# A post-norm stack of attention, MLP, state space and routed experts: weighting in the last stage, the residual sum of the state space and the last routed rows

## The chip, the cores and the metric

One core of a Trainium2 chip runs the whole program. The metric is the device time of one execution in microseconds (us). TensorE does the matrix products, VectorE (DVE in the views), ScalarE (ACT) and GpSimd (POOL) the rest, and SyncE's queue (SP) issues most transfers.

## What is computed

Four sublayers follow one another on 32 sequences of 256 tokens, 128 features wide, and each result is added to its input and normalised:

```
x = layernorm(x + attention(x))                     # 16 heads, causal, with a slope per head
x = layernorm(x + gated_mlp(x))                     # four wide products, silu and two gelu
x = layernorm(x + (x + mamba(layernorm(x))))        # selective scan over 256 steps, 16 states
x = layernorm(x + experts(x))                       # 16 experts, the 4 best of each token
```

In the third line x goes in twice, so that the sum before the norm is `2 x + mamba(...)`. In the fourth, a token's four expert results are weighted by a softmax over its four largest logits and summed.

## The kernel before, in words

Every engine runs an order written out by hand; semaphores alone tie the engines together. x stays in SBUF as `x_tok`. Four stages follow one another: attention, MLP, state space with routing, experts with their combination.

**State space** (`mamba_dve`, `mamba_pe`, `mamba_pool`, `mamba_act`). A batch is one sequence. It has 8 units of work (2 halves of the inner width, 4 quads of states): ScalarE writes the decays into PSUM, GpSimd the inputs (L1996, a ring of four buffers), VectorE scans (L1544) and multiplies by c (L1554), and TensorE sums the states into `y_ps` (L906). Into the units of batch b the engines weave what belongs to batch b-1 and b+1: `gated` (L1570) multiplies the sum of one half by its gate, `out_proj` (L915) projects into `out_ps`, which shares PSUM bank 7 with the second half of `y_ps`, `residual` adds 2 x to it in place (L1575) and takes the statistics (L1579, L1582), GpSimd turns the variance into a reciprocal root (L1896, L1898), and `normalise` (L1590) writes x3. `cap_rest` (L1560) and `step_size` (L1565) make the step sizes of the next batch.

**Routing** goes by pairs of batches and is woven in too. In the even batch of a pair `sort_slots` (L1634) writes the destinations of the pair before into `pay`, GpSimd's `find_rows` (L2030) turns them into row numbers, and 16 indirect transfers a pair (`send`, L2036) scatter the rows of `pay` to `gathered` in DRAM. There is one `pay` only: SP's `fill_x` (L560, L563) fills it for a pair after every transfer of the pair before has landed.

**The end of the state space.** GpSimd makes the last reciprocal root, then issues the 16 transfers of the last pair but one, then its part of the last pair's routing, then the 16 transfers of the last pair. SP waits for the first 16, fills `pay` again, and issues the loads of the experts' weights (L584 to L589) behind that. VectorE computes the four weights of every token (`gate_k`, L1765 to L1771) and takes the first expert's weights once all are loaded.

**Experts**: 272 tiles of 128 rows, in a loop of four tiles.

**Combination** (the last stage): 16 chunks of 512 tokens. A chunk's four results per token come in one 1 MB transfer into one of two buffers `y_k` (L612). ScalarE weights the last two results (L1339), VectorE adds the first two to x by multiply-adds (`accumulate`, L1850, 8 instructions), TensorE adds the two weighted results and VectorE's sum in PSUM by products with the identity (L1062, L1064), VectorE takes the statistics (L1857, L1860), GpSimd the reciprocal root, VectorE normalises (L1867), and SP stores the chunk (L626). VectorE's order in the loop is:

```
normalise(2 * cp - 2, 0, cp)
accumulate(2 * cp, 0, cp + 1)
statistics(2 * cp - 1, 1)
normalise(2 * cp - 1, 1, cp)
accumulate(2 * cp + 1, 1, cp + 1)
statistics(2 * cp, 0)
```

Of the kernel before, what the change touches and what calls it, by code (L numbers as in the profile page):

```python
# [21 lines left out]
P = 128  # L22
# [47 lines left out]
RT = 4  # L70
# [5 lines left out]
SCALED = 2  # L76
# [32 lines left out]
def post_ln_stack(nc, t, out):  # L109
    ctx = ExitStack()  # L110
    with ctx:  # L111
# [203 lines left out]
        ones_c, tri, neg_ident = late_carve(P), late_carve(P), late_carve(P)  # L315
# [91 lines left out]
        x3y_done, k_stat, k_var = sem("mamba_residual_done"), sem("mamba_stats"), sem("mamba_var")  # L407
# [16 lines left out]
        yk_loaded = [sem(f"results_loaded{j}") for j in range(2)]  # L424
# [50 lines left out]
        def _(sp):  # L475
# [106 lines left out]
            fill_x(LAST)  # L582
# [30 lines left out]
            for j in range(2):  # L613
                load_results(j, j)
# [14 lines left out]
            load_next(1, 1)  # L629
            with sp.Fori(1, CHUNKS // 2 - 1) as cp:  # L630
                for j in range(2):
                    load_next(2 * cp + j, j)
                    store(2 * cp + j - 2, j)
            for c in range(CHUNKS - 4, CHUNKS):
                store(c, c % 2)
# [214 lines left out]
        def mamba_pe(pe):  # L850
# [467 lines left out]
        def experts_act(act):  # L1318
# [13 lines left out]
            with act.Fori(0, CHUNKS // 2) as cp:  # L1332
                for j in range(2):
                    c = 2 * cp + j
                    act.wait_ge(yk_loaded[j], 16 * (cp + 1))
                    act.wait_ge(z_full, c + 1)
                    for k in range(SCALED):
                        for i in range(TPC):
                            nc.scalar.activation(y_scaled[j][:, k, i, :], y_k[j][:, i, TOP - SCALED + k, :], ACT.Copy,  # L1339
# [199 lines left out]
        def mamba_dve(dve):  # L1539
# [88 lines left out]
            def sort_slots(r):  # L1628

                wait_apart(dve, route_step, ROUTE * r + 9)  # L1630
                if not (isinstance(r, int) and r == 0):
                    wait_apart(dve, sent, PER_PAIR * r)
                for i in range(RT):
                    last = nc.vector.max(pay[:, i, D:D + SLOTS], slot1[:, i, :])  # L1634
                last.then_inc(route_step, 1)

            def batch(b, j, r, has_prev, has_next, routes, sends):
# [7 lines left out]
                if has_prev:  # L1645
                    residual(b - 1)
# [52 lines left out]
            nc.vector.tensor_scalar(neg_ident, ident, -1.0, None, ALU.mult)  # L1699
            nc.vector.memset(reset, 0.0).then_inc(mam_zero, 1)  # L1700
# [32 lines left out]
            sort_slots(LAST)  # L1733

        def experts_dve(dve):
# [105 lines left out]
            def accumulate(c, j, load):  # L1841
                dve.wait_ge(yk_loaded[j], 16 * load)
                dve.wait_ge(z_full, c + 1)
                for k in range(KEPT):
                    for i in range(TPC):
# [4 lines left out]
                        nc.vector.scalar_tensor_tensor(z[j][:, i, :], y_k[j][:, i, k, :],  # L1850
# [19 lines left out]

            accumulate(0, 0, 1)
            accumulate(1, 1, 1)
            statistics(0, 0)
            with dve.Fori(1, CHUNKS // 2) as cp:
                normalise(2 * cp - 2, 0, cp)
# [314 lines left out]
```

## Time and profile before

| | |
|---|---|
| median of 3 runs | 3335.59 us (3333.76 to 3344.41) |
| the profiled execution | 3333.85 us, of which its span is 3332.0 us |
| TensorE busy (matmul) | 2846.4 us, 85% of the span |
| VectorE busy | 2346.0 us, 70% |
| ScalarE busy | 1919.9 us, 58% |
| GpSimd busy | 1656.8 us, 50% |
| mean granted TensorE clock | 0.961 |

The span runs from the first instruction to the last. A busy share is a mean over stages with different limits, so the stages are looked at apart: state space from about 1480 to 2570 us, its end and the start of the experts to 2641, experts to 3218, combination to the end.

### The profile page before, as it was taken

To read this page: it belongs to the slowest core of one execution; us is meant where nothing else is said; L and a number is where in the kernel's file an instruction comes from. 1 tells how busy PE (TensorE), PEld (TensorE's weight loads), DVE (VectorE), ACT (ScalarE), POOL (GpSimd) and SP (SyncE) were. 2 spreads that over 40 slices of the span, in tenths; PEclk is the share of its full clock that TensorE was granted. 3 is DMA by queue.
4 is the path that set the end of the run, shared out by engine and by line. 5 is a ranking of instruction groups with operands and counts; after the bars stand their busy time and mean duration, and the time that the engine had idled before them with its cause. 6 is when DMAs were issued, how large, how long until landed. Compare 5 with 4: busy or idle time off the path is not lost. (4 is left out here: it accounts for less than half of the span.)

```text
span 3332.0 us, 64147 instructions
## 1 busy us (share of the span) xinstructions
PE 2846.4 (85%) x18106; PEld 2202.2 (66%) x18106; DVE 2346.0 (70%) x4679; ACT 1919.9 (58%) x4840; POOL 1656.8 (50%) x1454
## 2 busy tenths in 40 slices
PE   6999999999899999958888888888886399999975
PEld 4666666666588888846566665666564299999961
DVE  3666666666624234339999999999998477777767
ACT  3666666666554444437767677676774155555543
POOL 1111111111145345426788888888887444444431
PEclk9999999999999999979999999999999699999987
DMA  9333333333000000023343434334342522222236
GB/s 253 88 87 87 87 87 87 87 89 86 1 1 0 0 0 0 0 76 143 123 173 129 176 124 172 129 136 169 125 177 84 160 65 63 65 65 64 66 102 182
DMA packets 269493, 317.39 MB, mean 95 GB/s; under 512 B 31951, under 2 KB 238811, under 8 KB 261120
## 3 DMA queue, kind: packets, MB, share of 16 engines
q1 hardware_dynamic: 252544, 281.58, 27.7%
q0 software_dynamic: 16896, 35.17, 3.1%
q8 instruction: 25, 0.41, 0.1%
q14 instruction: 28, 0.23, 0.0%
HBM read 193.36 MB, written 115.97 MB: 93 GB/s over the span
## 5 line engine op out<-in xcount | busy, mean ns | idle before, releaser
L906 PE MATMUL ps<-arena,cst 128*128 128x256 f32 x2048 | 523.9, 401 | 128.7 <-DVE arena L1554 127.9
L1996 POOL TENSOR_TENSOR arena<-arena 128x1024 f32<-128x1024 f32 x256 | 602.7, 2358 | 31.8 <-DVE ps L1544 22.2
L1544 DVE TENSOR_TENSOR_SCAN ps<-ps,arena 128x1024 f32<-128x1024 f32 x256 | 585.3, 2286 | 10.3 <-ACT ps L1264 5.1
L906 PEld LDWEIGHTS ps<-arena,cst 128*128 128x128 f32 x2048 | 394.1, 198 | 242.8 <-DVE arena L1554 172.9
L1325 ACT ACTIVATE arena<-ps,arena 128x128 f32<-128x128 f32 x1088 | 310.5, 369 | 301.0 <-PE ps L1025 301.0
L2139 POOL DMA_INDIRECT results<-arena x272 | 274.9, 1011 | 314.6 <-DVE arena L1807 193.5
L1264 ACT ACTIVATE ps<-arena 128x255 f32<-128x255 f32 x1024 | 425.9, 462 | 0.8
L1096 ACT ACTIVATE arena<-ps,arena 128x128 f32<-128x128 f32 (+1 forms) x1024 | 343.6, 437 | 2.5 <-DVE arena L1380 2.5
L1025 PE MATMUL ps<-arena 128*128 128x128 f32 x2176 | 294.3, 279 | 40.5 <-DVE arena L1783 38.7
L1554 DVE TENSOR_TENSOR arena<-ps,arena 128x1024 f32<-128x1024 f32 x256 | 312.1, 1219 | 4.7 <-PE ps L906 0.2
L1380 DVE TENSOR_REDUCE arena<-ps 128x4 f32<-128x512 f32 (+1 forms) x256 | 245.0, 957 | 87.2 <-PE ps L682 80.3
L1025 PEld LDWEIGHTS ps<-arena 128*128 128x128 f32 x2176 | 265.8, 193 | 54.7 <-DVE arena L1783 54.6
L2036 POOL DMA_INDIRECT gathered<-late x256 | 258.8, 1011 | 69.1 <-issue 68.2
L1907 POOL TENSOR_TENSOR qT<-arena 128x512 fp32r<-128x512 f32 x64 | 81.2, 1269 | 419.2 <-ACT arena L1090 419.2
L1034 PE MATMUL ps<-arena 128*128 128x128 f32 x2176 | 287.8, 275 | 0.3 <-ACT arena L1325 0.3
L695 PE MATMUL ps<-cst,arena 128*128 128x128 f32 x1536 | 225.3, 283 | 52.5 <-ACT arena L1096 52.4
L1783 DVE COPY arena<-arena 128x1156 f32 x272 | 207.9, 764 | 84.3 <-issue 83.9
L1034 PEld LDWEIGHTS ps<-arena 128*128 128x128 f32 x2176 | 265.2, 192 | 0.5 <-ACT arena L1325 0.5
L1384 DVE COPY arena<-ps 128x1024 f32<-128x1024 f32 x128 | 155.8, 1217 | 134.1 <-PE ps L695 134.1
L695 PEld LDWEIGHTS ps<-cst,arena 128*128 128x128 f32 x1536 | 164.6, 142 | 110.1 <-issue 82.0
L1490 DVE SCALAR_TENSOR_TENSOR arena<-ps,arena 128x512 f32<-128x512 f32 x64 | 47.4, 750 | 254.3 <-PE ps L784 139.5
L682 PE MATMUL ps<-kT,qT 30*128 30x128 f32 (+1 forms) x1024 | 219.5, 309 | 1.6
(215 smaller groups left out, 5432.9 us busy)
## 6 DMA issues: line engine op xcount, KB each, us to landing
arena<-bc_rows SPq DMA_DIRECT2D x64, 2048.0 KB, 9.9
gathered<-arena SPq DMA_DIRECT2D x130, 560.0 KB, 8.0
arena<-gathered SPq DMA_DIRECT2D x272, 70.0 KB
arena<-results SPq DMA_DIRECT2D x16, 1024.0 KB, 5.6
results<-arena POOLq DMA_INDIRECT x272
arena<-L_attn_x SPq DMA_DIRECT2D x32, 128.0 KB, 2.2
x_tok<-arena SPq DMA_DIRECT2D x32, 128.0 KB, 2.0
late<-x_tok SPq DMA_DIRECT2D x16, 256.0 KB, 2.7
```

The source lines that it names most:

```text
L695: last = nc.tensor.transpose(pt_ps[q][:, kb, g, :], probs[q][:, g, kb * P:(kb + 1) * P], ident)
L906: last = nc.tensor.matmul(y_ps[h], ident, hc[q % RING_OUT][:, s, :], start=False, stop=quad == QUADS - 1 and s == SG - 1)
L1025: last = nc.tensor.matmul(h_ps[i % 2][:, m, :], w_t[i][:, m * P:(m + 1) * P], xgT[i % 2], start=True, stop=True)
L1034: last = nc.tensor.matmul(y_tps[i % 2], hid[i % 2][:, k, :], w_t[i][:, FF + k * D:FF + (k + 1) * D], start=k == 0, stop=k == FT - 1)
L1096: last = nc.scalar.activation(probs[q][:, g, :], s_ps[q][:, g, :], ACT.Exp, bias=neg_max[q][:, g:g + 1])
L1264: last = nc.scalar.activation(dA_ps[q % 2][:, s, 1:SEQ], dt_s[j][:, h, 1:SEQ], ACT.Exp, scale=a_neg[:, h, SG * quad + s:SG * quad + s + 1])
L1325: last_ = nc.scalar.activation(hid[i % 2][:, m, :], h_ps[i % 2][:, m, :], ACT.Gelu, bias=w_t[i][:, 2 * FF + m:2 * FF + m + 1])
L1544: nc.vector.tensor_tensor_scan(dA_ps[q % 2].rearrange("p s l -> p (s l)"), dA_ps[q % 2].rearrange("p s l -> p (s l)"), dBu[q % RING_IN].re ...
L1554: nc.vector.tensor_tensor(hc[q % RING_OUT], dA_ps[q % 2], c_all[j][:, SG * quad:SG * (quad + 1), :], ALU.mult).then_inc(hc_done, 1)
L1996: nc.gpsimd.tensor_tensor(dBu[q % RING_IN], b_all[j][:, SG * quad:SG * (quad + 1), :], du_s[:, h, :].unsqueeze(1).to_broadcast([P, SG, SEQ ...
L2036: nc.gpsimd.indirect_dma_start(gathered, bass.IndirectOffsetOnAxis(pay_i[:, i, k:k + 1], 0), pay[:, i, :], None, bounds_check=ALL_TILES * ...
L2139: nc.gpsimd.indirect_dma_start(results, bass.IndirectOffsetOnAxis(dest_i[i], 0), y_t[i], None, bounds_check=TOKENS * TOP - 1, oob_is_err=F ...
```

## The change

1. **Last stage.** `SCALED` goes from 2 to 3: ScalarE weights three results of each token (12 instructions a chunk for 8), VectorE adds one (4 instructions for 8), TensorE adds four products into PSUM for three. `AHEAD = 4` load buffers replace two; chunk c+4 is loaded once chunk c is used. VectorE's order becomes, for each chunk, `statistics(c - 1)`, `accumulate(c)`, `normalise(c - 1)`.
2. **The last pair's rows.** They get a buffer of their own, `last_pay`, filled without a wait for the transfers of the pair before. GpSimd's transfers of the last pair but one start ahead of the last reciprocal root (four of them), and the others are interleaved with the last pair's routing; VectorE's `sort_slots(LAST - 1)` moves ahead of the last `gated`.
3. **State space.** The residual sum leaves VectorE: TensorE multiplies x by twice the identity into `out_ps` (`twice_x`) ahead of `out_proj`, which then accumulates. `step_size` moves ahead of `gated`.

```diff
-SCALED = 2
+SCALED, AHEAD = 3, 4
...
+        last_pay = carve(RT, ROW)
+        last_pay_i = carve(RT, TOP).bitcast(mybir.dt.int32)
...
-        y_k = [carve(TPC, TOP, D) for _ in range(2)]
+        y_k = [carve(TPC, TOP, D) for _ in range(AHEAD)]
...
-            fill_x(LAST)
+            sp.dma_start(last_pay[:, :, D + SLOTS:], r_v[:, RT * TOP * LAST:RT * TOP * (LAST + 1)].rearrange("p (t k) -> p t k", k=TOP)
+                         ).then_inc(pay_x, 16)
+            sp.dma_start(last_pay[:, :, 0:D], x_tok[:, RT * LAST:RT * (LAST + 1), :]).then_inc(pay_x, 16)
...
-                load_results(c + 2, j)
+                load_results(c + AHEAD, j)
...
-            load_next(1, 1)
-            with sp.Fori(1, CHUNKS // 2 - 1) as cp:
-                for j in range(2):
-                    load_next(2 * cp + j, j)
-                    store(2 * cp + j - 2, j)
+            with sp.Fori(0, CHUNKS // AHEAD - 2) as cq:
+                for j in range(1, AHEAD + 1):
+                    load_next(AHEAD * cq + j, j % AHEAD)
+                    store(AHEAD * cq + j - 1, (j - 1) % 2)
...
+            def twice_x(b):
+
+                ge(pe, x3t_free, b)
+                pe.wait_ge(yg_done, HALF * (b + 1))
+                nc.tensor.matmul(out_ps, two_ident, x_tok[:, bass.ds(TPB * b, TPB), :], start=True, stop=False)
+
             def out_proj(b):
+                twice_x(b)
                 pe.wait_ge(yg_done, HALF * (b + 1))
-                ge(pe, x3t_free, b)
                 for i in range(TPB):
                     for h in range(HALF):
                         last = nc.tensor.matmul(out_ps[:, i, :], yg[:, h, i * P:(i + 1) * P], out_wt[:, h, :],
-                                                start=h == 0, stop=h == HALF - 1)
+                                                start=False, stop=i == TPB - 1 and h == HALF - 1)
...
-            def residual(b):
+            def statistics(b):
 
                 dve.wait_ge(out_full, b + 1)
-                nc.vector.scalar_tensor_tensor(out_ps, x_tok[:, bass.ds(TPB * b, TPB), :], 2.0, out_ps,
-                                               ALU.mult, ALU.add).then_inc(x3y_done, 1)
-                dve.wait_ge(x3y_done, b + 1)
...
                 if has_next:
                     cap_rest(b + 1)
+                    step_size(b + 1, 1 - j)
                 gated(b, j, 0)
-                if has_next:
-                    step_size(b + 1, 1 - j)
...
+            sort_slots(LAST - 1)
             gated(BATCH - 1, 1, 1)
-            residual(BATCH - 1)
+            statistics(BATCH - 1)
             normalise(BATCH - 1)
-            sort_slots(LAST - 1)
...
+            def step_of(c, j4, load, stores):
+
+                statistics(c - 1, (j4 + 1) % 2)
+                accumulate(c, j4, load)
+                normalise(c - 1, (j4 + 1) % 2, stores)
+
             accumulate(0, 0, 1)
-            accumulate(1, 1, 1)
-            statistics(0, 0)
...
+            with dve.Fori(0, CHUNKS // AHEAD - 1) as cq:
+                for j in range(1, AHEAD + 1):
+                    step_of(AHEAD * cq + j, j % AHEAD, cq + 1 + j // AHEAD, 2 * cq + 1 + (j - 1) // 2)
...
+            EARLY = 4
+            find_rows(LAST - 1)
+            for n in range(EARLY):
+                send(n // TOP, n % TOP)
             pool.wait_ge(k_var, TPB * BATCH)
             rsqrt(pool, TPB, k_eps, BATCH, k_rstd)
```

The orders below are of the program, not of time. VectorE, the middle of an odd batch of the state space, before (L1544 is the scan, which this list prints as SCALAR_TENSOR_TENSOR; L1560 `cap_rest`, L1570 `gated`, L1565 `step_size`, L1554 the product with c):

```order
L1544 SCALAR_TENSOR_TENSOR ps<-ps,arena 128x1024
L1559 REGISTER_ALU
L1560 SCALAR_TENSOR_TENSOR ps<-ps,arena 128x512
L1570 TENSOR_TENSOR arena<-ps,arena 128x256
L1565 TENSOR_TENSOR arena<-ps,arena 128x512
L1554 TENSOR_TENSOR arena<-ps,arena 128x1024
```

And now (L1556 scan, L1572 `cap_rest`, L1577 `step_size`, L1582 `gated`, L1566 the product with c):

```order
L1556 SCALAR_TENSOR_TENSOR ps<-ps,arena 128x1024
L1571 REGISTER_ALU
L1572 SCALAR_TENSOR_TENSOR ps<-ps,arena 128x512
L1577 TENSOR_TENSOR arena<-ps,arena 128x512
L1582 TENSOR_TENSOR arena<-ps,arena 128x256
L1566 TENSOR_TENSOR arena<-ps,arena 128x1024
```

`step_size` has moved from behind `gated` to ahead of it. TensorE at the start of a batch, before (L906 the last sum of the batch before, L915 `out_proj`, L872 the next batch's projection):

```order
L906 MATMUL ps<-arena,cst 128x256 x4
L911 ISA
L915 MATMUL ps<-arena 128x128 x4
L870 REGISTER_ALU
L872 MATMUL ps<-arena 40x256 x2
```

And now (L912, L927 and L878 are the same three, L920 is `twice_x`):

```order
L912 MATMUL ps<-arena,cst 128x256 x4
L919 ISA
L920 ISA
L920 MATMUL ps<-x_tok,late 128x256
L927 MATMUL ps<-arena 128x128 x4
L876 REGISTER_ALU
L878 MATMUL ps<-arena 40x256 x2
```

One product of 256 columns stands between the last sum and `out_proj`. GpSimd after the last batch, before (L1896 and L1898 the reciprocal root, L2030 `find_rows`, L2036 `send`, L2002 to L2025 its part of the last pair's routing):

```order
L1896 TENSOR_TENSOR veps<-mv,eps_c 128x2
L1898 TENSOR_TENSOR rstd<-veps,half_neg 128x2
L2030 TENSOR_SCALAR late<-late 128x16
L2036 DMA gathered<-late 133120x140 x16
L2002 TENSOR_TENSOR late<-late 128x64
L2008 TENSOR_TENSOR late<-late 128x64
L2011 TENSOR_SCALAR late<-late 128x64
L2016 TENSOR_TENSOR late<-late 128x64
L2020 TENSOR_TENSOR late<-late 128x64
L2025 TENSOR_TENSOR late<-late 128x16
```

And now (L2041 `find_rows`, L2047 `send`, L1907 and L1909 the reciprocal root, L2013 to L2031 the routing):

```order
L2041 TENSOR_SCALAR late<-late 128x16
L2047 DMA gathered<-late 133120x140 x4
L1907 TENSOR_TENSOR veps<-mv,eps_c 128x2
L1909 TENSOR_TENSOR rstd<-veps,half_neg 128x2
L2047 DMA gathered<-late 133120x140 x4
L2013 TENSOR_TENSOR late<-late 128x64
L2047 DMA gathered<-late 133120x140
L2019 TENSOR_TENSOR late<-late 128x64
L2022 TENSOR_SCALAR late<-late 128x64
L2027 TENSOR_TENSOR late<-late 128x64
```

Four transfers stand ahead of the reciprocal root, and the routing no longer stands behind all sixteen.

## Rows read from the trace of the kernel before

**Rows 1.** Windows: us, then busy time (x instructions) by engine, clock, DMA share, GB/s.

```profile
1500.00:2570.00 1070.00, 873.52 (x3718) 651.08 (x3718) 1000.85 (x1187) 754.63 (x1754) 907.27 (x670) 0.96 0.38 144
...
2641.00:3218.00 577.00, 534.50 (x4624) 519.86 (x4624) 446.15 (x1632) 310.51 (x1088) 274.35 (x272) 0.99 0.23 63
```

**Rows 2.** Timeline of VectorE, two batches of the state space; brackets: idle before, releaser.

```profile
2009.31 0.42 DVE L1570 TENSOR_TENSOR arena<-ps,arena 128x256 f32<-128x256 f32 x1 [0.30 <-PE ps L906]
2009.65 0.68 DVE L1565 TENSOR_TENSOR arena<-ps,arena 128x512 f32<-128x512 f32 x1
...
2026.17 0.43 DVE L1575 SCALAR_TENSOR_TENSOR ps<-x_tok,ps 128x256 f32<-128x256 f32 x1 [0.32 <-PE ps L915]
...
2043.21 0.42 DVE L1570 TENSOR_TENSOR arena<-ps,arena 128x256 f32<-128x256 f32 x1 [1.03 <-PE ps L906]
```

**Rows 3.** A group by line, VectorE, 1480 to 2600 us: busy, mean ns, idle before.

```profile
L1590 DVE TENSOR_SCALAR arena<-ps,mv,rstd 128x128 f32<-128x128 f32 x64 | 22.9, 399 | 13.6 <-POOL rstd L1898 13.6
```

**Rows 4.** Timeline of TensorE in the same batches (two records to a float32 product).

```profile
2009.11 0.59 PE L903 MATMUL ps<-arena 128*128 128x256 f32 x2
...
2024.85 1.15 PE L915 MATMUL ps<-arena 128*128 128x128 f32 x8 [0.61 <-DVE arena L1570]
```

**Rows 5.** Timeline of GpSimd in the same pair of batches.

```profile
2031.56 0.27 POOL L2030 TENSOR_SCALAR late<-late 128x16 int32<-128x16 f32 x1 [1.00 <-DVE late L1634]
...
2067.34 0.72 POOL L1898 TENSOR_TENSOR rstd<-veps,half_neg 128x2 f32<-128x2 f32 x1
```

**Rows 6.** Timeline of GpSimd: the 114th, 227th and last of 256 sends, and its root.

```profile
2108.75 0.98 POOL L2036 DMA_INDIRECT gathered<-late  x1 [3.39 <-issue]
...
2574.46 0.20 POOL L1896 TENSOR_TENSOR veps<-mv,eps_c 128x2 f32<-128x2 f32 x1 [9.50 <-DVE mv L1582]
...
2584.10 0.97 POOL L2036 DMA_INDIRECT gathered<-late  x1 [3.84 <-issue]
...
2605.96 0.22 POOL L2025 TENSOR_TENSOR late<-late 128x16 f32<-128x16 f32 x1 [1.85 <-DVE late L1626]
...
2628.09 0.97 POOL L2036 DMA_INDIRECT gathered<-late  x1 [0.30 <-issue]
```

**Rows 7.** Timeline of SP's queue, VectorE and TensorE, last `gated` to first expert.

```profile
2571.34 0.43 DVE L1570 TENSOR_TENSOR arena<-ps,arena 128x256 f32<-128x256 f32 x1 [2.08 <-PE ps L906]
...
2604.30 0.62 SPq L584 DMA_DIRECT2D arena<-L_ffn_w  x1
...
2630.64 1.22 DVE L1771 TENSOR_REDUCE arena<-x_feat 128x64 f32<-128x1024 f32 x1
...
2636.95 10.20 SPq L604 DMA_DIRECT2D arena<-gathered  x6
2641.04 0.38 PEld L1017 LDWEIGHTS ps<-cst,arena 128*128 128x128 f32 x2 [31.53 <-issue]
```

**Rows 8.** Timeline of VectorE, last stage: chunk 0's statistics, then chunks 14 and 15.

```profile
3232.49 0.89 DVE L1857 BATCH_NORM_STATS2 arena<-ps 128x6 f32<-128x128 f32 x4 [2.69 <-PE ps L1064]
...
3319.53 1.13 DVE L1850 SCALAR_TENSOR_TENSOR arena<-arena 128x128 f32<-128x128 f32 x4
3320.59 0.89 DVE L1857 BATCH_NORM_STATS2 arena<-ps 128x6 f32<-128x128 f32 x4
...
3323.40 1.36 DVE L1867 TENSOR_SCALAR arena<-ps,mv,rstd 128x128 f32<-128x128 f32 x4 [1.40 <-POOL rstd L1898]
...
3324.68 0.88 DVE L1857 BATCH_NORM_STATS2 arena<-ps 128x6 f32<-128x128 f32 x4
```

**Rows 9.** Timeline of ScalarE and TensorE, the last stage's first two chunks.

```profile
3225.30 4.94 ACT L1339 ACTIVATE arena<-arena 128x128 f32<-128x128 f32 x16 [10.15 <-DMA arena<-results]
...
3227.88 3.71 PE L1062 MATMUL ps<-arena,cst 128*128 128x512 f32 x4 [11.52 <-ACT arena L1339]
...
3231.43 1.02 PE L1064 MATMUL ps<-arena,cst 128*128 128x512 f32 x2
```

**Rows 10.** Windows of two chunks of the last stage; columns as in rows 1.

```profile
3262.00:3274.60 12.60, 7.62 (x12) 2.68 (x12) 9.32 (x42) 4.89 (x16) 2.41 (x4) 0.86 0.71 206
```

More of the change, by code:

```diff
@@ L314, in post_ln_stack @@
         rb_b, r_bias = late_carve(EXPERTS), late_carve(EXPERTS)
-        ones_c, tri, neg_ident = late_carve(P), late_carve(P), late_carve(P)
+        ones_c, tri, neg_ident, two_ident = [late_carve(P) for _ in range(4)]
         logits, found = late_carve(RT, EXPERTS + TOP), late_carve(RT, EXPERTS + TOP)
@@ L423, in post_ln_stack @@
         y_sent = [sem(f"results_sent{j}") for j in range(QUAD)]
-        yk_loaded = [sem(f"results_loaded{j}") for j in range(2)]
+        yk_loaded = [sem(f"results_loaded{j}") for j in range(AHEAD)]
         acc_step = sem("combined_steps")
@@ L612, in load_results @@
                 sp.dma_start(y_k[j].rearrange("p t k d -> p t (k d)"), res_v[:, bass.ds(TPC * c, TPC), :]).then_inc(yk_loaded[j], 16)
-            for j in range(2):
+            for j in range(AHEAD):
                 load_results(j, j)
@@ L1331, in experts_act @@
             gate_v = gate_k.rearrange("p t k -> p (t k)")
[L1332 to L1335, printed above, removed]
+            with act.Fori(0, CHUNKS // AHEAD) as cq:
+                for j in range(AHEAD):
+                    c = AHEAD * cq + j
+                    act.wait_ge(yk_loaded[j], 16 * (cq + 1))
                     act.wait_ge(z_full, c + 1)
@@ L1626, in store_slots, with sort_slots @@
                 nc.vector.tensor_reduce(mask_new, mask.rearrange("p t e -> p e t"), AX.X, ALU.add).then_inc(route_step, 1)
-            def sort_slots(r):
+            def sort_slots(r, rows=pay, reused=True):
                 wait_apart(dve, route_step, ROUTE * r + 9)
-                if not (isinstance(r, int) and r == 0):
+                if reused and not (isinstance(r, int) and r == 0):
                     wait_apart(dve, sent, PER_PAIR * r)
                 for i in range(RT):
-                    last = nc.vector.max(pay[:, i, D:D + SLOTS], slot1[:, i, :])
+                    last = nc.vector.max(rows[:, i, D:D + SLOTS], slot1[:, i, :])
                 last.then_inc(route_step, 1)
@@ L1645, in batch @@
                 if has_prev:
-                    residual(b - 1)
+                    statistics(b - 1)
                 scan(b, j, 1)
@@ L1699, in mamba_dve @@
             nc.vector.tensor_scalar(neg_ident, ident, -1.0, None, ALU.mult)
+            nc.vector.tensor_scalar(two_ident, ident, 2.0, None, ALU.mult)
             nc.vector.memset(reset, 0.0).then_inc(mam_zero, 1)
@@ L1732, in mamba_dve @@
             store_slots(LAST)
-            sort_slots(LAST)
+            sort_slots(LAST, last_pay, False)
         def experts_dve(dve):
@@ L1839, in experts_dve, with accumulate @@
             KEPT = TOP - SCALED
-            def accumulate(c, j, load):
-                dve.wait_ge(yk_loaded[j], 16 * load)
+            def accumulate(c, j4, load):
+                j = j4 % 2
+                dve.wait_ge(yk_loaded[j4], 16 * load)
                 dve.wait_ge(z_full, c + 1)
@@ L1869, in normalise @@
                                             ALU.subtract, ALU.mult).then_inc(f_done, 1)
+            def step_of(c, j4, load, stores):
+                statistics(c - 1, (j4 + 1) % 2)
+                accumulate(c, j4, load)
+                normalise(c - 1, (j4 + 1) % 2, stores)
             accumulate(0, 0, 1)
[L1872 to L1881 removed]
+            with dve.Fori(0, CHUNKS // AHEAD - 1) as cq:
+                for j in range(1, AHEAD + 1):
+                    step_of(AHEAD * cq + j, j % AHEAD, cq + 1 + j // AHEAD, 2 * cq + 1 + (j - 1) // 2)
+            for c in range(CHUNKS - AHEAD + 1, CHUNKS):
+                step_of(c, c % AHEAD, c // AHEAD + 1, (c - 1) // 2 + 1)
             statistics(CHUNKS - 1, 1)
@@ L2098, in mamba_pool @@
             mamba_pairs(pool, body)
+            EARLY = 4
+            find_rows(LAST - 1)
+            for n in range(EARLY):
+                send(n // TOP, n % TOP)
             pool.wait_ge(k_var, TPB * BATCH)
             rsqrt(pool, TPB, k_eps, BATCH, k_rstd)
-            find_rows(LAST - 1)
+            for n in range(EARLY, 2 * EARLY):
+                send(n // TOP, n % TOP)
+            below_largest(LAST)
+            for n in range(2 * EARLY, 2 * EARLY + 1):
+                send(n // TOP, n % TOP)
+            find_mask(LAST)
+            masked_weight(LAST)
+            send(2, 1)
+            store_weight(LAST)
+            send(2, 2)
+            count_mask(LAST)
+            for n in range(2 * EARLY + 3, RT * TOP):
+                send(n // TOP, n % TOP)
+            find_rows(LAST, last_pay, last_pay_i)
             for i in range(RT):
                 for k in range(TOP):
-                    send(i, k)
-            below_largest(LAST)
-            find_mask(LAST)
-            masked_weight(LAST)
-            store_weight(LAST)
-            count_mask(LAST)
-            find_rows(LAST)
-            for i in range(RT):
-                for k in range(TOP):
-                    send(i, k)
+                    send(i, k, last_pay, last_pay_i)
         @block.gpsimd
```

26 lines of the change are left out of this document (11 added, 15 removed).

## The prediction

> **What bounds the kernel now.** I read the windows by stage first. In the state space VectorE is busy for 1001 of 1070 us at a granted clock of 0.96 [rows 1]: what it does and waits for sets that stage, unless somebody else paces it. In the last stage nobody is near full: two chunks take 12.6 us, of which VectorE works 9.3, TensorE 7.6, ScalarE 4.9, and the DMA engines are busy for 0.71 [rows 10]; that is a stage of hand-overs. Between the two lies a stretch from about 2570 to 2641 us in which almost nothing computes.
>
> Then the timelines. In the state space VectorE waits for TensorE ahead of `gated`, 0.30 us in one batch and 1.03 in another, and 0.32 ahead of the residual [rows 2]. It also waits for GpSimd's reciprocal root ahead of `normalise`, 13.6 us in all [rows 3], and that wait matters more than its size. In the even batch GpSimd waits 1.00 us for `sort_slots`; from there to the end of the odd batch's root, 36.5 us later, it shows no wait for VectorE [rows 5]. So a pair of batches has two halves: from the odd `normalise` to the even `sort_slots` VectorE leads, and from there to the odd `normalise` GpSimd leads, with VectorE waiting at its end. What VectorE saves in the second half only lengthens that wait.
>
> **State space, part by part.** Removed from VectorE: 32 residual sums of 0.43 us [rows 2]. Added to TensorE: 32 products of 256 columns, ahead of `out_proj` and behind the same wait for `gated`. A product of that shape takes 0.59 us alone, and `out_proj`, four products of 128 columns, takes 1.15 [rows 4], half of which is 0.58; inside a stream the start is hidden, so I take 0.45, with 0.59 as the upper end and 1.2 should the clock be at its lower level. In an even batch the statistics began 0.32 + 0.43 us after VectorE was free, and `out_proj` was what it waited for; now they begin 0.32 + 0.45 after it. That is nothing gained (+0.4 lost at most with the low clock). In an odd batch `take_largest` covers the product and some 0.2 us is won, but in the half that GpSimd leads. I cost the whole edit at 0, between -0.5 (gain) and +0.4 a batch.
>
> `step_size` ahead of `gated` fills the wait there: it takes 0.68 us, some 0.6 of it in a stream [rows 2], and saves the smaller of the wait and 0.6. In the even batches, in the half that GpSimd leads, that is lost. On the odd batches from 5 to 31 the timeline has seven waits of 1.03 and seven of 0.30 to 0.38 (both kinds in rows 2): 7 x 0.6 + 7 x 0.3 = 6.3 us. The first five batches send nothing, GpSimd does not lead, and they wait 0.5 to 1.0: 5 x 0.55 = 2.8. Sum **-9 us**, between -3 (GpSimd takes more of it, or more batches meet a low clock) and -15 (fewer do).
>
> **The end of the state space.** Of the 256 sends the 114th and the 227th stand behind a pause of 3.39 and 3.84 us [rows 6], 113 sends apart: it goes by their number. The 227th is the third of the last pair but one, and so now falls among the four sends ahead of the last root. VectorE is free from 2569.26, 2.08 us ahead of the last `gated` [rows 7], and sorts in 0.4; GpSimd's first send follows 1.2 us later, as it did, so at about 2570.9, and the four sends, at 1.28 each (from the last 32, in rows 6) plus the pause, end near 2579.5. The root, which stood at 2574.46 [rows 6], moves back by 5.0 us, and with it the last x3, the last logits and SP, which stores x3 before it loads anything. SP then does not wait for sends: the weights' first load goes from 2604.30 [rows 7] to about 2585. The sends and routing follow: four sends to 2585.7, eight more woven into the routing to 2598.3, `find_rows`, then sixteen with the 1.15 us that the first one took, to about 2620.6, where the last one ended at 2629.06 [rows 6].
>
> The first expert needs three things. Sends landed and first rows loaded: before, SP's first row load stood at 2636.95, behind the issue of the weights, and TensorE started 4.1 us later [rows 7]; now 2620.6 + 1.4 to land + 1.6 for SP to read its row numbers + 4.1 = 2627.7. Weights loaded: 36.7 us at most from first issue to TensorE's start [rows 7], plus some contention with sends, so 2622 to 2625. VectorE's gates: they ended 25.9 us after `count_mask` (2605.96 to 2631.86) [rows 6, 7], which moves to about 2591.9, so 2618. The sends end last: **-13 us**. Without the pause in that place it would be -17; with the weights 6 us late, -9.
>
> **The last stage.** VectorE's chain for one chunk is: statistics to `normalise` 2.81 us (3320.59 to 3323.40, of which 1.40 wait for the root), `normalise` 1.28, and two halves of `accumulate` at 1.06 [rows 8]; before, all in a row, (3324.68 - 3232.49) / 15 = 6.15 a chunk. Now one half is left, and it lies inside the wait of 1.40. VectorE needs 2.81 + 1.28 = 4.09. ScalarE needs 12 instructions at 4.94 / 16 [rows 9], 3.7. TensorE needs four products: two at the low clock took 3.55 (3227.88 to 3231.43), so 0.89 each at the full one, and one alone took 1.02 [rows 9]: 3.6 to 4.1. With two PSUM buffers a chunk's products start after the `normalise` two chunks back: over two chunks that is 4.09 + 3.7 + two hand-overs of 0.17 = 8.1, no more than VectorE's own pace. The DMA engines are busy for 0.71 x 6.3 = 4.5 us a chunk [rows 10], which is a floor only if their share cannot pass 1; four buffers let loads run ahead. So the pace is 4.1 to 4.5; I take 4.3. The start is later: ScalarE ends chunk 0 at 3229.0, and TensorE takes two products at the low clock and two at the full one, so its statistics move from 3232.49 to 3234.8. The end is 3234.8 + 15 x 4.3 + 4.1 = 3303.4 against 3328.8: **-25.5 us** (-28.5 to -22.5).
>
> One rule speaks against this pace. The granted clock of that stage is 0.86 in rows 10, between its levels of 1.2 and 2.4 GHz, with TensorE busy for 60%; in the experts it is 0.99 at 93% [rows 1]. The new pace has TensorE busy for 3.7 of 4.3 us, nearer to the experts, and I take the full level. The Trainium skill (TensorE: Matmul & The Clock Gate, "A second HAM failure mode: psum-queue depth-cycling") says that a TensorE which idles briefly between groups while PSUM banks are cycled swings between its two levels; by that the stage would give 19.5, not 25.5. The experts' row does not bear it out, though they alternate two PSUM buffers too.
>
> **Sum.** -9 - 13 - 25.5 = -47.5, from the profiled execution's own 3333.85: 3286.4. The median of the runs shown is 1.7 above that execution, so I forecast **3288 us**, and 3274 to 3302 for this case alone.
>
> **The rivals.**
> - *The last stage keeps a swinging clock.* Place: the four products. Four at a mean of 0.77 to 0.86 take 4.3 to 4.8 us, and the pace goes to 4.5 to 5.0, say 4.7: 6 us less gained, 3294. For it: rows 10. Against: the denser work.
> - *The state space gives nothing back.* `twice_x` does not take the residual off the path but lengthens the path by a product, and GpSimd's 36.5 us swallow the rest [rows 2, 5]; at the end the weights land late. 0 - 9 - 25.5: 3301. In this sense the change would not do what it says.
> - *The low clock holds through the last stage.* Four products at 1.78 are 7.1 us, and TensorE sets 7.2 a chunk: the end is at 3236.6 + 15 x 7.2 + 4.1 = 3348.7, 20 later than before, which eats the other two gains: 3334, no change. Against it: the clock rose in 3.6 us of products from idle in rows 9.
> - *TensorE becomes the bound of the state space (slower).* Its work there is 873.5 x 0.96 = 839 us at full clock, 26.5 a batch of 33.9 us (2009.31 to 2043.21), 27 with the new product [rows 1, 2]. Below a mean clock of 0.80 it no longer fits; below 0.76 the batches lose over 1.8 us each, 58 in all, and the kernel is slower by more than 0.3%; at 0.70 it loses about 150 us, 3440. Against it: 0.96 [rows 1], and the added work is ahead of an idle time, not in it.
>
> **How the numbers follow.** Forecast 0.60, swinging clock 0.20, nothing from the state space 0.12, low clock 0.03, TensorE as bound 0.02, and 0.03 for what I did not see, shared. A measurement of this kernel can tell about 0.3%, 10 us, from no change. The first three are faster: 0.93 with their part of the rest; no change 0.05, slower 0.02. The range of 3270 to 3308 takes in the first three with the ends of their terms.
>
> **What would show it.** Right: `gated` of the odd batches waits less by 0.3 or 0.6 while VectorE's wait ahead of the odd `normalise` grows; even statistics start as late as before; the 3.8 us pause ahead of the last root; the first expert near 2619 (2641 less 13 and the 9 of the state space); one step of 4.1 to 4.5 in the last stage with TensorE's clock above 0.95. Wrong: pairs shorter by over 1 us (GpSimd doesn't lead), a first expert that waits for weights rather than rows, a last stage paced by DMA landings, or a `normalise` there that waits for its store.

## The result and the profile after

The changed kernel takes **3284.35 us** (median of four runs, 3283.00 to 3288.27) against 3334.68 for the kernel before on the same chip (four runs, 3333.12 to 3344.41): a ratio of 0.9845, 95% interval 0.9824 to 0.9866, 50 us less. The forecast was 3288. The profiled execution took 3283.14, 50.7 less than that of before. Ratios below are each against the kernel before on the same chip; on the chip of e1 to e4 a quarter to a half of the executions of each kernel, the one before too, took 20 to 30 us longer at a lower granted clock (in the profile of e4, which is one of them, the first `normalise` of the state space stands 25 us later), so these four are read by stages.

Cut at the same events, the two profiled executions differ like this (us; the first `normalise` of the state space stands at 1528.00 and 1527.60):

| stretch | before | after | difference | forecast |
|---|---|---|---|---|
| 30 batches, first to 31st `normalise` | 1021.0 | 1011.6 | -9.4 | -9 |
| from there to TensorE's first transposition of the experts | 92.08 | 77.75 | -14.3 | -13 |
| experts | 575.62 | 573.62 | -2.0 | 0 |
| first accumulation to first statistics of the last stage | 7.40 | 10.08 | +2.7 | +2.3 |
| 15 steps of the last stage | 92.19 | 64.83 | -27.4 | -27.7 |

Windows of the kernel after (columns as in [rows 1]): most of the state space, and the last stage without its first products.

```profile
1500.00:2560.00 1060.00, 885.40 (x3781) 661.76 (x3781) 990.81 (x1160) 753.15 (x1755) 907.56 (x671) 0.96 0.38 145
...
3210.00:3273.00 63.00, 54.45 (x118) 20.00 (x116) 53.46 (x234) 49.69 (x166) 18.37 (x30) 1.00 0.79 242
```

The state space has its clock of 0.96 still. The last stage has 1.00, where [rows 10] had 0.86: TensorE is busy for 54.45 of 63 us, 86%.

**State space.** VectorE's timeline after, the places of [rows 2, 3], in one pair of batches:

```profile
2004.63 0.69 DVE L1577 TENSOR_TENSOR arena<-ps,arena 128x512 f32<-128x512 f32 x1
2005.24 0.41 DVE L1582 TENSOR_TENSOR arena<-ps,arena 128x256 f32<-128x256 f32 x1
...
2021.82 0.50 DVE L1588 BATCH_NORM_STATS2 stats<-ps 128x6 f32<-128x128 f32 x2 [0.66 <-PE ps L927]
...
2060.03 2.30 DVE L1556 TENSOR_TENSOR_SCAN ps<-ps,arena 128x1024 f32<-128x1024 f32 x1 [1.70 <-ACT ps L1276]
...
2063.34 0.73 DVE L1599 TENSOR_SCALAR arena<-ps,mv,rstd 128x128 f32<-128x128 f32 x2 [1.00 <-POOL rstd L1909]
```

`gated` follows `step_size` without a wait; the even statistics wait 0.66, about what wait and residual took before (0.32 and 0.43). A scan in the odd batch waits 1.70 for ScalarE's decays, a wait that came only three times before. The view of waits over the 30 batches from the first to just ahead of the 31st `normalise` (us in total, times, longest), VectorE, then GpSimd and ScalarE, kernel after:

```profile
DVE ps L1556 <- ACT ps L1276: 20.7, 13, 4.0
DVE arena L1599 <- POOL rstd L1909: 13.2, 13, 1.0
DVE stats L1588 <- PE ps L927: 9.8, 15, 0.7
...
DVE arena L1582 <- PE ps L912: 3.9, 13, 0.3
...
POOL late L2031 <- DVE late L1629: 24.4, 14, 4.1
...
POOL late L2041 <- DVE late L1643: 15.7, 14, 4.6
...
ACT late L1288 <- POOL late L2013: 34.5, 14, 4.9
```

The same view of the kernel before:

```profile
DVE arena L1570 <- PE ps L906: 24.1, 30, 1.0
DVE arena L1590 <- POOL rstd L1898: 10.6, 13, 1.0
...
DVE ps L1544 <- ACT ps L1264: 4.4, 3, 2.7
...
POOL late L2020 <- DVE late L1620: 30.7, 14, 4.7
...
POOL late L2030 <- DVE late L1634: 17.4, 14, 4.7
```

VectorE's wait ahead of `gated` lost 20.2 us, yet the batches lost 9.4. GpSimd's two waits for VectorE, `store_weight` for the reciprocal (L2020, now L2031) and `find_rows` for the sorted slots (L2030, now L2041), lost 6.3 and 1.7, together 8.0. GpSimd's work is the same in both (876 us), so this is most of the 9.4. The rest of what VectorE saved went into its own waits: for the decays 16.3 more, for the projection 5.6 more, for the root 2.6 more. The decays are late because ScalarE waits for GpSimd's `below_largest` (L2013; 34.5 us, 21.1 before) ahead of them.

**The end of the state space**, timeline of GpSimd, SP, VectorE and TensorE after, answering to [rows 6, 7]:

```profile
2566.64 0.97 POOL L2047 DMA_INDIRECT gathered<-late  x1 [3.34 <-issue]
...
2568.89 0.23 POOL L1907 TENSOR_TENSOR veps<-mv,eps_c 128x2 f32<-128x2 f32 x1
...
2575.08 0.63 SPq L588 DMA_DIRECT2D arena<-L_ffn_w  x1
...
2608.31 0.98 POOL L2047 DMA_INDIRECT gathered<-arena  x1 [0.31 <-issue]
2614.08 1.43 DVE L1792 COPY arena<-arena 128x1156 f32 x2 [7.11 <-issue]
2614.94 11.52 SPq L608 DMA_DIRECT2D arena<-gathered  x8
2616.91 0.45 PE L1029 MATMUL ps<-cst,arena 128*128 128x128 f32 x1 [31.73 <-DMA arena<-gathered]
```

The pause falls ahead of the last root; the weights' first load no longer waits for sends. The last send's record ends at 2609.29, but SP loads rows only at 2614.94; the view of waits says what it stood for:

```profile
SPq L601 <- DMA gathered<-arena: 6.4, 1, 6.4
```

SP had issued its last bias at 2607.18, and 6.4 later, at 2613.6, the send had landed: 4.3 us behind its record. The Trainium skill (Perfetto Trace Analysis, "DMA Instruction — SWDGE (GPSIMD)") says that such a record ends when the descriptors are written, and not when the data has moved; this row agrees. VectorE's first weights (L1792) came at 2614.08, so sends and weights ended within half a microsecond of each other. The last bias, a load of 1 MB, was still landing when the last sends were issued: the send whose record ends at 2606.72 landed 2.5 behind it, the last two 5.3 and 4.3.

**The last stage**, VectorE and TensorE after, answering to [rows 8, 9]:

```profile
3202.88 5.21 PE L1074 MATMUL ps<-arena,cst 128*128 128x512 f32 x6 [12.68 <-ACT arena L1351]
...
3208.78 2.74 PE L1074 MATMUL ps<-arena,cst 128*128 128x512 f32 x6
...
3208.99 0.89 DVE L1867 BATCH_NORM_STATS2 arena<-ps 128x6 f32<-128x128 f32 x4 [8.94 <-PE ps L1076]
...
3229.74 1.37 DVE L1877 TENSOR_SCALAR arena<-ps,mv,rstd 128x128 f32<-128x128 f32 x4 [1.01 <-DMA out<-arena]
...
3272.54 1.37 DVE L1877 TENSOR_SCALAR arena<-ps,mv,rstd 128x128 f32<-128x128 f32 x4 [0.39 <-POOL rstd L1909]
3273.82 0.88 DVE L1867 BATCH_NORM_STATS2 arena<-ps 128x6 f32<-128x128 f32 x4
```

Three products took 5.21 us in the first chunk and 2.74 in the second; the granted clock was 0.54 over the former, near the lower of its two levels (1.2 GHz), and 1.00 over the latter. Between the first statistics (3208.99) and the last (3273.82) lie 15 steps of 4.32. Steps without a wait for a store take 4.12 (3268.42 to 3272.54); six wait for one, up to 1.0 us, 3.5 in all. Before, VectorE waited for GpSimd's root in every one of the 15 steps, 1.5 of its 6.15 us, and for no load (view of waits from the first to the last statistics):

```profile
DVE arena L1867 <- POOL rstd L1898: 22.3, 15, 1.6
```

In the new order a part of `accumulate` fills this wait.

### The profile page after: what moved, and what is told of

Read it like the earlier page. It is cut to its first block and busy times, and to the rows that moved or that the text cites. A ratio compares the mean times of both kernels' runs of the same rounds, so it can differ in the third digit from the quotient of the medians.

```text
span 3281.2 us, 64177 instructions
## 1 busy us (share of the span) xinstructions
PE 2856.4 (87%) x18202; PEld 2213.2 (67%) x18202; DVE 2319.8 (71%) x4584; ACT 1936.9 (59%) x4904; POOL 1658.5 (51%) x1454
## 3 DMA queue, kind: packets, MB, share of 16 engines
q1 hardware_dynamic: 252544, 281.58, 27.7%
## 5 line engine op out<-in xcount | busy, mean ns | idle before, releaser
L2007 POOL TENSOR_TENSOR arena<-arena 128x1024 f32<-128x1024 f32 x256 | 602.7, 2358 | 33.3 <-DVE ps L1556 22.6
L912 PE MATMUL ps<-arena,cst 128*128 128x256 f32 x2048 | 519.4, 399 | 103.2 <-DVE arena L1566 102.5
L1556 DVE TENSOR_TENSOR_SCAN ps<-ps,arena 128x1024 f32<-128x1024 f32 x256 | 585.4, 2287 | 25.4 <-ACT ps L1276 21.4
L912 PEld LDWEIGHTS ps<-arena,cst 128*128 128x128 f32 x2048 | 393.1, 197 | 216.6 <-DVE arena L1566 145.9
L1566 DVE TENSOR_TENSOR arena<-ps,arena 128x1024 f32<-128x1024 f32 x256 | 312.0, 1219 | 4.7 <-PE ps L912 0.2
L2047 POOL DMA_INDIRECT gathered<-late x240 | 242.3, 1010 | 62.8 <-issue 61.8
L1792 DVE COPY arena<-arena 128x1156 f32 x272 | 208.1, 765 | 82.0 <-issue 81.6
L1113 ACT COPY arena<-ps 128x512 f32<-128x512 f32 x128 | 74.9, 585 | 250.3 <-PE ps L701 250.3
```

The costliest lines, as they stand in the source:

```text
L912: last = nc.tensor.matmul(y_ps[h], ident, hc[q % RING_OUT][:, s, :], start=False, stop=quad == QUADS - 1 and s == SG - 1)
L1556: nc.vector.tensor_tensor_scan(dA_ps[q % 2].rearrange("p s l -> p (s l)"), dA_ps[q % 2].rearrange("p s l -> p (s l)"), dBu[q % RING_IN].re ...
L1566: nc.vector.tensor_tensor(hc[q % RING_OUT], dA_ps[q % 2], c_all[j][:, SG * quad:SG * (quad + 1), :], ALU.mult).then_inc(hc_done, 1)
L2007: nc.gpsimd.tensor_tensor(dBu[q % RING_IN], b_all[j][:, SG * quad:SG * (quad + 1), :], du_s[:, h, :].unsqueeze(1).to_broadcast([P, SG, SEQ ...
```

## The experiments

**One part at a time, on the kernel before.** *e1*, last stage:

```diff
-SCALED = 2
+SCALED, AHEAD = 3, 4
...
```

> The kernel before with the edit of the last stage alone (four load buffers, ScalarE weighting three results). Theory: the stage does not depend on when it begins, so this gives what the profile after shows for it: a step of 4.1 to 4.5 us, first statistics 2.7 us later than before, 24.5 to 25.5 us in all, about 3309. Rival (the parts help each other, as when loads of the last stage gain from an earlier or later start, or the clock depends on what stands before): under 20 or over 30 us.

Median 3325.06, lowest of 12 runs 3309.31 against 3333.62 for the lowest of the 35 of before (ratio 0.9934, interval 0.9903 to 0.9964). Stages: steps of 4.23, 28.8 us less over fifteen; first statistics 3.1 later. A gain of 24 to 26, as expected: the stage is worth the same without the other parts.

*e2*, the end of the state space:

```diff
-            fill_x(LAST)
...
+            sp.dma_start(last_pay[:, :, 0:D], x_tok[:, RT * LAST:RT * (LAST + 1), :]).then_inc(pay_x, 16)
...
+            EARLY = 4
+            find_rows(LAST - 1)
+            for n in range(EARLY):
+                send(n // TOP, n % TOP)
...
```

> The kernel before with the end of the state space alone: own buffer for the last pair's rows, sends woven into the last routing, VectorE's sort ahead of the last gating. Theory: SP no longer waits for sends ahead of the weights, and what comes last is the landing of the last sends and of the weights, both on DMA engines that are full: first expert 14 us earlier, about 3320. Rival (part of those 14 us came from the state space, or from its two-fold product standing ahead of the last projection): under 10 us, over 3324.

Median 3325.26, lowest 3319.60 (ratio 0.9967, 0.9941 to 0.9993). From the 31st `normalise` to the first expert 77.74 us, with the whole change 77.75, before 92.08: all 14.3 belong to this part. The experts took 574.0; with this part 573.4 to 575.0 in all runs, without it 575.1 to 576.2, so about 1.5 us there are its doing.

*e3* and *e4*, the state space with both edits, and with `step_size` alone (the diff is that of e4; e3 has `twice_x` besides, as in the change):

```diff
                     cap_rest(b + 1)
+                    step_size(b + 1, 1 - j)
                 gated(b, j, 0)
-                if has_next:
-                    step_size(b + 1, 1 - j)
```

> The kernel before with both edits of the state space (step size ahead of the gating, two-fold product on TensorE), everything else as before. Theory (GpSimd leads the second half of a pair): pairs of batches shorter by 0.6 us in the mean, 9 to 10 us in all, about 3325; VectorE's waits for GpSimd's root and for ScalarE's decays, which wait for GpSimd too, grow to over 30 us together. Rival (VectorE leads all through): the 32 residual sums and the filled waits come off whole, 14 + 21 us.

> The kernel before with step size ahead of the gating and nothing else; the residual stays on VectorE. Theory: moving the residual to TensorE is worth nothing, so this gives the same 9 to 10 us as both edits, about 3325. Rival (the residual's 0.43 us on VectorE is on the path): half of it or less, 3329 and above; other rival (the two-fold product is a loss): 12 us and more, below 3322.

Lowest runs 3322.82 and 3325.97 (ratios 0.9973, 0.9944 to 1.0003, and 0.9971, 0.9942 to 0.9999; the totals do not separate them). The 30 batches took 1014.1 and 1013.8 us, where kernels without either edit took 1021.0 (before), 1021.0 (e1) and 1024.2 (e2). This is 7 us, not 9 to 10, but kernels with the same state space differ by 3 us here. So moving `step_size` gives the whole gain and the two-fold product nothing that shows. With both edits VectorE's waits for root and decays come to 33, over 30 as expected. VectorE's waits in the same 30 batches show where the 30 sums of 0.43 went; e3, then e4:

```profile
DVE ps L1550 <- ACT ps L1270: 19.8, 13, 3.8
DVE arena L1593 <- POOL rstd L1901: 13.2, 13, 1.0
DVE stats L1582 <- PE ps L921: 9.8, 15, 0.7
```

```profile
DVE ps L1544 <- ACT ps L1264: 13.4, 13, 4.0
DVE arena L1590 <- POOL rstd L1897: 13.2, 13, 1.0
...
DVE ps L1575 <- PE ps L915: 4.2, 13, 0.3
```

With the sum taken off VectorE, it waits 6.4 more for the decays and 5.6 more for the projection: 12.0, and 30 sums are 12.9. Its wait for the root is the same in both.

**Who sets a pair.** *e5*, on the kernel after: the two steps that GpSimd waits for, sooner.

```diff
                 times_c(b, j, 0)
+                if sends and j == 0:
+                    sort_slots(r - 1)
                 if has_prev:
                     statistics(b - 1)
...
                     step_size(b + 1, 1 - j)
+                if odd:
+                    invert_sum(r)
                 gated(b, j, 0)
```

> The changed kernel with two small steps of VectorE earlier in a pair: the sort of slots ahead of the statistics of the even batch (not behind two more scans), the reciprocal of the weight sum ahead of the gating of the odd one (not behind it). GpSimd waits for just these two, 0.85 and 1.03 us a pair. Theory (GpSimd's 65 us of work set the pair): both waits go, a pair falls from 67.9 to about 66.1 us, 20 to 26 us in all. Rival (VectorE leads, or the two together do): only VectorE's own idle time is filled, the 0.4 us of the sort in the wait for the projection, 13 x 0.4 = 5 us or less.

**3247.10 us** (ratio 0.9730, 0.9717 to 0.9743): 37 less than the changed kernel, more than expected. The 30 batches take 974.1, a pair 64.8 where nothing is held up. GpSimd's timeline, and then the window of one pair, from a send in one odd batch to the like one in the next:

```profile
1988.51 0.29 POOL L2031 TENSOR_TENSOR late<-late 128x64 f32 x1
...
2007.02 0.29 POOL L2041 TENSOR_SCALAR late<-late 128x16 int32<-128x16 f32 x1
```

```profile
1990.30:2055.10 64.80, 55.39 (x243) 41.60 (x241) 62.26 (x76) 47.99 (x112) 59.98 (x45) 0.97 0.41 156
```

Both waits are gone, but for one of 2.6 us. The expectation took one pair's 1.03 for `store_weight`; over all pairs that wait was 24.4 and the other 15.7, together 40.1, and 37.5 came off the batches.

The other kernels bear this out. These are the 30 batches in each, and GpSimd's two waits in them (us):

| kernel | both waits | 30 batches | batches less waits |
|---|---|---|---|
| before, e1, e2 | 48.1, 48.2, 51.3 | 1021.0, 1021.0, 1024.2 | 972.9, 972.8, 972.9 |
| e3, e4 | 42.3, 41.7 | 1014.1, 1013.8 | 971.8, 972.1 |
| after, e8, e9, e10 | 40.1, 41.7, 38.0, 41.2 | 1011.6, 1013.0, 1009.6, 1012.8 | 971.5, 971.3, 971.6, 971.6 |
| e6 | 49.9 | 1021.2 | 971.3 |
| e5, e7, e11, e12 | 2.6, 2.6, 2.6, 4.6 | 974.1, 975.2, 974.5, 977.4 | 971.5, 972.6, 971.9, 972.8 |

What is left, 971 to 973, is GpSimd's work and its other waits, which are nearly the same in all. Any engine's time is its work and its waits; what the table adds is that nothing else of GpSimd's changed from kernel to kernel. Kernels with the same state space scatter by 3 us, as do these two waits.

*e6* moves ScalarE's exponential of the router, which waits for GpSimd's `below_largest` and holds up the decays, behind one more group of decays; *e7* has e5 and e6 together.

```diff
-                if routes and j == 1:
-                    router_exp(r)
                 if has_next:
                     silu_uz(b + 1, 1 - j)
                 decays(b, j, 2)
+                if routes and j == 1:
+                    router_exp(r)
```

> The changed kernel with the router's exponential of ScalarE (which waits 2.7 us for GpSimd in an odd batch) behind one more group of decays. Theory (GpSimd sets the pair): VectorE's wait for the decays, 20 us in 13 pairs, goes, its wait for the root grows by as much, and a pair keeps its 67.9 us: within 3 us of the changed kernel. Rival (ScalarE's late decays are a new bound that the moved step size has laid bare): pairs shorter by 1 to 1.7 us, 13 to 20 us in all.

> Both of the former. Theory (GpSimd sets the pair until its two waits are gone; then VectorE is near its 63 us of work a pair and any late decay counts): as the sooner routing alone or up to 8 us better, pairs of 65.5 to 66.1. Rival (ScalarE sets the pair): as the later exponential alone.

*e6* takes 3293.68 (0.9869, 0.9854 to 0.9884), 9 **more** than the changed kernel, outside the 3 us that were expected; its 30 batches take 1021.2. Waits of VectorE, then of GpSimd:

```profile
DVE arena L1599 <- POOL rstd L1909: 35.8, 13, 5.6
DVE ps L1572 <- PE ps L898: 12.0, 17, 1.0
...
POOL late L2031 <- DVE late L1629: 34.1, 14, 4.1
```

The scan's wait for the decays went and the one for the root grew by 22.6: ScalarE was not the bound. But VectorE now waits longer ahead of `cap_rest` (12.0 for 6.6), its reciprocal comes later behind the root, and GpSimd waits 9.7 more for that. Why TensorE's product for `cap_rest` comes later there was not followed up. *e7* takes 3247.71 (0.9734, 0.9721 to 0.9748), the same as e5.

*e12* is e5 with the residual sum back on VectorE:

```diff
+                nc.vector.scalar_tensor_tensor(out_ps, x_tok[:, bass.ds(TPB * b, TPB), :], 2.0, out_ps,
+                                               ALU.mult, ALU.add).then_inc(x3y_done, 1)
...
-                twice_x(b)
```

> The sooner routing with the residual back on VectorE (32 sums of 0.43 us) and no two-fold product on TensorE. Theory (GpSimd, now without a wait, sets the pair at 64.8 us, and the even batch's sum costs what the wait for the longer projection cost): pairs longer by 0 to 0.3, 0 to 4 us in all. Rival (with GpSimd's waits gone VectorE leads, and its 0.86 us a pair count whole): 9 to 14 us slower than the sooner routing.

3251.42 us (0.9753, 0.9739 to 0.9766); the batches take 977.4 against 974.1. Of 13 us of sums 3 show, within the scatter: GpSimd sets the pair here too.

**The end.** *e8*, two early sends:

```diff
-            for n in range(EARLY):
+            for n in range(2):
                 send(n // TOP, n % TOP)
...
-            for n in range(EARLY, 2 * EARLY):
+            for n in range(2, 2 * EARLY):
```

> The changed kernel with two sends, not four, ahead of the last reciprocal root; the 227th send with its pause of 3.34 us then stands behind it. Theory (what comes last before the experts is the landing of the last sends, 4.3 us each on DMA engines that the weights keep full): the root is 4.4 us earlier and with it the weights' first load, the sends end 0.9 earlier, the weights end ahead of them and the last sends land in 1.5 to 2.5: first expert 2 to 4 us earlier. Rival (the weights end last in any case, or the pause moves everything behind it): no change within 1 us, or up to 3 us later.

3283.38 us (0.9836, 0.9822 to 0.9849), no change; 76.69 us to the first expert, where kernels with four early sends took 76.3 to 78.2. The 2 to 4 us that were expected did not come. The timeline:

```profile
2571.74 1.03 POOL L2047 DMA_INDIRECT gathered<-late  x1 [2.77 <-issue]
...
2612.50 0.98 POOL L2047 DMA_INDIRECT gathered<-arena  x1 [0.30 <-issue]
...
2616.15 4.43 SPq L608 DMA_DIRECT2D arena<-gathered  x5
```

The pause moved behind the root (2568.25 to 2568.97) and the last send landed sooner (SP loads 2.7 us behind the record, not 5.7), but the sends end 1.8 later after the 31st `normalise` (71.98 for 70.13), not 0.9 earlier: with two sends less ahead of the root GpSimd waits 1.25 there for VectorE's variance, and its first send stood 1.1 later. The two cancel but for 1.1.

**The last stage's two halves**, on the kernel after: *e9* has `SCALED, AHEAD = 2, 4`, *e10* has `SCALED, AHEAD = 3, 2` (and one count of stores to wait for, which follows from it). Both keep the new order of VectorE.

> The changed kernel with four load buffers but ScalarE weighting two results again, VectorE two. Theory (a step is what VectorE does in a row, statistics 1.41, two halves of the accumulation 2.15, normalise 1.28, some hand-overs of 0.1): a step of 4.9 to 5.0 us for 4.32, 9 to 10 us more over 15 steps, 1 to 2 less at the start, where TensorE has one product less per chunk; 7 to 9 us slower than the changed kernel in all. Rival (the load buffers alone bring it): a step within 0.1 of 4.32.

> The changed kernel with ScalarE weighting three results but two load buffers. Theory (loads ahead are needed: a buffer is free only when ScalarE has worked 3.6 us on it, and the next load takes 5.6 to 7.8 us to land, 10 to 11.5 for two chunks): a step of 5.2 to 5.8 us, 13 to 22 us slower than the changed kernel, with VectorE, TensorE and ScalarE waiting for landings in turn. Rival (what counts is VectorE's row of work): a step of 4.3 to 4.5, within 3 us.

*e9*: 3288.25 us (0.9862, 0.9846 to 0.9877); a step of 4.93, as expected, and a start 3.0 earlier, more than expected; 6 us slower by these two, 4 by the totals. VectorE works in one row:

```profile
3227.28 0.89 DVE L1867 BATCH_NORM_STATS2 arena<-ps 128x6 f32<-128x128 f32 x4
...
3228.74 1.21 DVE L1860 SCALAR_TENSOR_TENSOR arena<-arena,x_tok 128x128 f32<-128x128 f32 x4
3229.88 1.13 DVE L1860 SCALAR_TENSOR_TENSOR arena<-arena 128x128 f32<-128x128 f32 x4
3230.93 1.36 DVE L1877 TENSOR_SCALAR arena<-ps,mv,rstd 128x128 f32<-128x128 f32 x4
```

*e10*: 3312.22 us (0.9933, 0.9919 to 0.9946); a step of 6.17, beyond what was expected and no better than the 6.15 of before. Timeline, and then windows of two stretches of two chunks:

```profile
3238.69 3.61 ACT L1351 ACTIVATE arena<-arena 128x128 f32<-128x128 f32 x12 [4.86 <-DMA arena<-results]
...
3242.43 5.48 PE L1074 MATMUL ps<-arena,cst 128*128 128x512 f32 x6 [4.78 <-ACT arena L1351]
```

```profile
3237.83:3249.00 11.17, 6.57 (x9) 2.82 (x10) 3.77 (x17) 7.23 (x24) 1.21 (x2) 0.69 0.79 249
3249.00:3257.00 8.00, 7.40 (x16) 2.41 (x14) 7.16 (x32) 3.62 (x12) 2.41 (x4) 1.00 0.45 130
```

ScalarE waits for a landing, TensorE for ScalarE, and TensorE's next three products take twice their time, at a granted clock of 0.50, the lower level, where it was 1.00 over the three that took 2.74. Loads pace the stage, and the clock adds to it.

**All together.** *e11* has e5, two early sends, and four store buffers for two:

```diff
-        y_out = [carve(TPC, D) for _ in range(2)]
+        y_out = [carve(TPC, D) for _ in range(AHEAD)]
...
```

> The sooner routing (sort of slots and reciprocal earlier), two early sends, and four store buffers in place of two in the last stage. Theory: the state space as in the sooner routing (31 batches in 974 us), the end 1.1 us shorter, and the last stage's step down from 4.26 to 4.32 to about 4.1 us, which is what its steps without a wait for a store take: 1 + 3 us less than the sooner routing, 3242 to 3245. Rival (the stores' landings are hidden, or the step is then set by the loads): 3246 to 3248.

**3243.92 us** (0.9727, 0.9714 to 0.9740), the fastest kernel here, by its total not to be told from e5. By stages: 974.5 for the batches (the 31 of the expectation are these 30), steps of 4.13, and 75.17 to the first expert. VectorE's waits in the last stage have no store any more:

```profile
DVE arena L1867 <- PE ps L1076: 9.3, 1, 9.3
...
DVE arena L1878 <- POOL rstd L1910: 3.6, 10, 1.4
```

## Why the prediction came out as it did

- **The state space, -9: right in size, incomplete in its reason.** `step_size` filled the wait ahead of `gated` (24.1 to 3.9 us), and the residual's move was worth nothing (e3 against e4). The prediction said that VectorE's wait ahead of the odd `normalise` would grow, and it did, from 10.6 to 13.2. More was lost one step earlier, at the scan behind ScalarE's decays (4.4 to 20.7), which stand behind GpSimd's `below_largest`: the same leader through another engine, as e6 showed. And the split "VectorE leads one half, GpSimd the other" left out that GpSimd waits for VectorE twice a pair, 30.7 and 17.4 us before ([rows 5] have the second alone). Most of the gain of the move is the 8.0 us by which these two waits fell. That the size came out within half a microsecond is in part luck: kernels with the same state space scatter by 3 us. e5 took both away, and the batches lost 37.5 us more: with this in sight, the 0.69 of `step_size` was the smaller lever.
- **The end, -13: -14.3 measured.** Pause, root, weights and sends went nearly as worked out: the root stood 29.7 us behind the 31st `normalise` (25.5 before, so 4.3 later; 5.0 forecast), the weights 35.9 (36.0), the end of the last send 70.1 (71.6). Two terms of the first expert were mis-sized and cancelled: the last send landed 4.3 us behind its record, not 1.4, and TensorE began 2.0 behind SP's load, not 4.1. That they cancelled was luck. No row stood behind the 1.4: in the kernel before, the last send had landed 5.8 us after its start, 4.9 behind its record. The last bias shared the DMA engines with the last sends (a share of 0.78 from 2607 to 2613.6), and is the likely cause of their late landing; that was not tried. That the sends end last held by half a microsecond only. The -2.0 within the experts was not foreseen; VectorE now copies its first weights ahead of the first transposition (2614.08 and 2616.91), where before the like copy was behind it. That this is the cause was argued, not tried.
- **The last stage, -25.5: -24.7 measured.** The step was 4.32 for 4.3, the start 2.7 later for 2.3. The stores' landings, listed as a sign of being wrong, are there, and cost 0.2 a step (e11); without them the step is 4.13, VectorE's 4.09 of the prediction, so that the 4.3 in between was met partly by luck. e9 and e10 show that neither half does it alone: four buffers with two scaled results leave VectorE's row at 4.93, three scaled results with two buffers leave the loads at 6.17. The first is still two thirds of the gain. Both have VectorE's new order, and the trace of before names it as the likely source of these two thirds, as it waited 1.5 us a step for the root there and for no load; no run has the old order with four buffers, so what order and buffers bring apart is not shown.
- **The rivals.** *Swinging clock*: not here. The granted clock was 1.00 from 3210 on, with two PSUM buffers in turn and TensorE busy for 86%. In e10 it was 0.50, the lower level, over three products behind an idle time of 4.78 us for want of input, and 1.00 over the next three. The Trainium skill (TensorE: Matmul & The Clock Gate, "A second HAM failure mode: psum-queue depth-cycling") ties such swings to short idle times between groups while banks are cycled; two buffers are cycled in both kernels, so by these rows the cycling alone did not bring it here. *Nothing from the state space*: refuted by the 9.4. *Low clock through the last stage* and *TensorE as bound of the state space*: not seen, clocks of 1.00 and 0.96.

## What to carry to other kernels

When two engines pace each other in turn, look for every wait of the leader for the follower, however short, and over all repetitions: here moving two operations of 0.17 and 0.40 us forward was worth 37 us, and taking 13 us of work off the follower nothing to 3. A wait that vanishes at one place and comes back at another engine's may have one cause behind both; follow it to the engine that shows no wait. A pipelined stage can need more buffers, a better order and less work on its longest engine together: here less work on VectorE with two buffers showed nothing (6.17 for 6.15). When the same wait is compared in two kernels, both stretches must end at the same event: one more wait of 1.8 us would have hidden that the wait for the root grew.

## What the runs showed of the hardware

The send that stands behind a pause goes by its number: in all fourteen kernels the 114th and the 227th stood behind one, of 2.8 to 3.9 us, and with two early sends it was still the 227th, though a root and a wait lay ahead of it (2.77). Three products of the last stage took 2.74 us at a granted clock of 1.00, and 5.48 at 0.50 behind an idle time of 4.78, in the same stage of the same run (e10): there starving TensorE cost twice.
